# Staggering the two token halves from the first feed-forward to the second router

**Profiler page.** One profiled execution on the slowest core, in us unless ns is written; L12 is line 12 of the kernel. 1 busy time (PEld: TensorE's weight loads), 2 busy tenths in 40 slices (PEclk: granted clock), 3 DMA queues, 4 the chain that ended last, 5 costly groups with the idle time before them and its releaser, 6 DMA issues. The chain is left out here.

```text
span 539.2 us, 6784 instructions
## 1 busy us (share of the span) xinstructions
PE 441.3 (82%) x2316; PEld 362.0 (67%) x2316; DVE 324.3 (60%) x588; ACT 216.3 (40%) x401; POOL 198.0 (37%) x173
## 2 busy tenths in 40 slices
PE   0899729999999999999999447349999998879910
PEld 0444328878888888888888423248889897768800
DVE  4799982825544435555433789863896575555516
ACT  1301036433433434544332376234232387667700
POOL 3399721013333333233322000030000677777435
PEclk9999959999999999999999777858999999898965
DMA  8800020055424324243110481020000479998584
GB/s 297 319 2 0 1 59 1 1 155 191 122 87 134 114 92 137 83 123 108 40 39 1 186 308 33 1 78 0 2 1 0 128 251 269 279 297 267 166 263 152
DMA packets 23482, 64.53 MB, mean 120 GB/s; under 512 B 3586, under 2 KB 10891, under 8 KB 22488
## 3 DMA queue, kind: packets, MB, share of 16 engines
q1 hardware_dynamic: 19512, 55.78, 32.1%
q0 software_dynamic: 3072, 8.12, 4.7%
q10 hardware_dynamic: 864, 0.19, 0.2%
HBM read 53.80 MB, written 10.55 MB: 119 GB/s over the span
## 5 line engine op out<-in xcount | busy, mean ns | idle before, releaser
L513 POOL TENSOR_TENSOR SGW<-SGF,CWB 128x512 f32<-128x512 f32 x44 | 60.2, 1368 | 148.3 <-ACT SGF L533 115.0
L688 PE MATMUL PS<-XHI,WHI 128*128 128x512 f32 x200 | 79.0, 395 | 1.7 <-DVE HF L586 1.3
L688 PE MATMUL PS<-XLO,WHI 128*128 128x512 f32 x200 | 78.6, 393 | 0.0
L688 PE MATMUL PS<-XHI,WLO 128*128 128x512 f32 x200 | 78.1, 390 | 0.0
L539 ACT ACTIVATE HHI<-HF 128x512 fp32r<-128x512 f32 x50 | 31.6, 632 | 106.9 <-DVE HF L586 78.6
L586 DVE TENSOR_TENSOR HF<-SGW,PS 128x512 f32<-128x512 f32 x44 | 30.3, 688 | 73.4 <-POOL SGW L513 73.4
L1055 POOL DMA_INDIRECT XG<-xn_rows,SRC x32 | 33.2, 1036 | 65.2 <-DVEq L1296 55.7
L701 PE MATMUL PS<-WHI,HLO 128*128 128x256 f32 x200 | 56.6, 283 | 0.0
L701 PE MATMUL PS<-WLO,HHI 128*128 128x256 f32 x200 | 56.6, 283 | 0.0
L701 PE MATMUL PS<-WHI,HHI 128*128 128x256 f32 x200 | 56.5, 283 | 0.0
L593 DVE TENSOR_TENSOR HLO<-HF,HHI 128x512 fp32r<-128x512 f32 x50 | 34.5, 691 | 28.6 <-ACT HHI L539 27.9
(11 more groups left out here) (224 smaller groups left out, 951.4 us busy)
## 6 DMA issues: line engine op xcount, KB each, us to landing
W<-in_w SPq DMA_DIRECT2D x24, 704.0 KB, 5.9
WRAW<-in_wall SPq DMA_DIRECT2D x25, 384.0 KB, 4.4
CWB<-cw_rows SPq DMA_DIRECT2D x8, 512.0 KB, 3.8
y_rows<-ZR SPq DMA_DIRECT2D x8, 512.0 KB, 5.4
SWRAW<-in_swall SPq DMA_DIRECT2D x1, 2304.0 KB, 11.0
TOEP<-in_toep SPq DMA_DIRECT2D x4, 512.0 KB, 11.0
CWB<-cw_rows SPq DMA_DIRECT2D x4, 448.0 KB, 3.7
CWB<-cw_rows SPq DMA_DIRECT2D x4, 384.0 KB, 3.7
```

Source lines behind the costliest of these rows:

```text
L513: nc.gpsimd.tensor_tensor(SGW[:, n % 2, :], SGF[:, n % 2, :], CWB[:, y % CWR, h * HT:(h + 1) * HT], ALU.mult).then_inc(f_weighted, 1)
L688: last = nc.tensor.matmul(PS[:, bank, :], w[:, n // 2 % WCH, at:at + P], a[:, k, tokens(n), :].rearrange("p b t -> p (b t)"), start=(m == ...
```

**Starting point.**

| what | value |
|---|---|
| median of three timed runs | 539.69 us (537.8 to 542.15) |
| the profiled execution's own time | 540.99 us |
| its span in the trace | 539.2 us |
| PE, busy share of the span | 82% |
| PEld | 67% |
| DVE | 60% |
| ACT | 40% |
| POOL | 37% |

**Reference program.**

```python
x = x + _L0_xattn_ref(ctx, ctx, _layernorm(x), ssm_kernel, D, 8)        # long convolution
x = x + _L0_ffn_ref(_layernorm(x), gate_w, w1, w2, shared_w1, shared_w2)
#   16 experts of 176 hidden columns, top 6, plus a shared expert of 352;
#   "combine" is zero where an expert isn't chosen:
#   silu(x @ gate) * (x @ up) for every expert, times combine, @ down
x = x + _L1_xattn_ref(8, 128, 256, time_decay, time_first, _layernorm(x), ctx)
#   WKV: a scan over the 128 tokens of each sequence and channel
x = x + _L1_ffn_ref(_layernorm(x), w_norm, w_router, w_gate, w_up, w_down,
                    sw_gate, sw_up, sw_down, w_shared_gate)
#   RMS norm, 32 experts of 176 columns, top 4, at most 128 tokens for each expert,
#   plus sigmoid(x @ w_shared_gate) * (a shared expert of 704 columns)
```

**Modification.** The three code blocks become one. The units are ordered by half: 0 to 24 are the 25 chunks of half 0, 25 to 49 those of half 1, 50 to 55 the shared expert's six chunks for half 0, and 56 to 61 for half 1. The WKV, the norms and the router of half 0 are put between the units of half 1 of the first feed-forward; those of half 1 between and behind units 50 to 55. Every unit now loads, rounds and takes the rest of its own chunk (the shared chunks are appended to the same array and ring), and the broadcast routing factors are loaded by half. Router and softmax of the first feed-forward stand ahead of unit 0. From unit 52 on GpSimd takes the weights' rests, from unit 50 on also the hidden rows' rests. For half 0 the WKV's sums of denominator and numerator are two VectorE additions instead of identity matmuls. The RMS norm's root is taken together with the layer norm's. The zero rows are written during units 6 to 21. The arrays of the WKV hold one half and share memory with the experts' buffers; the experts' rounded weights go into the chunk ring.

The diff, cut to the order of the work on each engine and the new functions:

```diff
-NU = 2 * NCH
+NUB = 2 * NCH
+NU = NUB + 2 * NSC
+NSRC = NCH + NSC
+NR = 2 * (NCH - NSH)
+POOLED = NUB + 2
...
-        def place(n):
-            return n // 2, n % 2
+        def place(n):
+            if n < NUB:
+                return n // NCH, n % NCH
+            return (n - NUB) // NSC, (n - NUB) % NSC
...
+                for n in range(NU):
+                    if n + 2 >= NSH + 2 and n + 2 < NU and routed_unit(n + 2) is not None:
+                        spread(n + 2)
+                    if n + RAW + 2 < NU:
+                        load_chunk(n + RAW + 2)
+                    if 6 <= n < 22:
+                        sp.dma_start(z[n - 6], ZR[:, :]).then_inc(zero_rows, 16)
+                    if 24 <= n < 24 + WR // 2:
+                        g = n - 24
+                        sp.dma_start(W1_1[:, 2 * g:2 * g + 2, :, :], w1_1[:, 2 * g:2 * g + 2, :, :]).then_inc(ring_w1[g], 16)
+                    if NUB + 4 <= n < NUB + 4 + WR2 // 4:
+                        q = n - NUB - 4
+                        sp.wait_ge(f_hid, NUB)
+                        sp.wait_ge(f_weighted, NR)
+                        sp.dma_start(W2_1[:, 4 * q:4 * q + 4, :, :],
+                                     w2_1[:, 4 * q:4 * q + 4, :, :]).then_inc(ring_w2[q], 16)
+                    if n == 49:
+                        rows_out(0)
+                rows_out(1)
...
+                for n in range(NUB):
+                    if routed_unit(n) is not None:
+                        weighted(n)
+                    if n == 47:
+                        gp.wait_ge(c_back, 2)
+                        nc.gpsimd.memset(STEP[:, :, :, 0:1], HIGH).then_inc(c_pad, 1)
+                for n in range(NUB, NUB + NSC):
+                    chunk_rest(n + 2)
+                    hidden_rest(n)
+                    if n == NUB + 1:
+                        plain(0)
+                plain(1)
+                for n in range(NUB + NSC, NU):
+                    if n + 2 < NU:
+                        chunk_rest(n + 2)
+                    hidden_rest(n)
                 gp.wait_ge(tables_ok, 1)
-                gp.wait_ge(d_rows, 16)
...
+                def reciprocals(h):
+                    for u in (2 * h, 2 * h + 1):
+                        act.wait_ge(c_den[h], u % KT + 1)
+                        den = side(u) if h else unit(EE, u)
+                        nc.scalar.activation(unit(GUESS, u), den, ACT.Ln).then_inc(c_ln, 1)
+                    for u in (2 * h, 2 * h + 1):
+                        act.wait_ge(c_ln, u + 1)
+                        nc.scalar.activation(unit(GUESS, u), unit(GUESS, u), ACT.Exp, scale=-1.0).then_inc(c_guess, 1)
...
+                act.wait_ge(f_shifted, 1)
+                nc.scalar.activation(EX0[:, :, :], SH0[:, :, :], ACT.Exp).then_inc(f_exp, 1)
+                for n in range(NUB):
                     if n >= 1:
-                        shared_round(n - 1)
+                        round_hidden(n - 1)
+                        round_chunk(n + 2)
                     if n == 2:
-                        act.wait_ge(d_shifted, 1)
-                        nc.scalar.activation(EX[:, :, :], SH[:, :, :], ACT.Exp).then_inc(d_exp, 1)
-                        nc.scalar.activation(SIG[:, :], lg[:, :, E1], ACT.Exp, scale=-1.0).then_inc(d_exp, 1)
-                    shared_silu(n)
-                    if n in (6, 7):
-                        round_weights(n - 6)
-                shared_round(NS - 1)
+                        act.wait_ge(f_cwtp, 1)
+                        for q in range(2):
+                            nc.scalar.activation(CWT[:, q * HT:(q + 1) * HT], PS[0:E0, b_side + q, :],
+                                                 ACT.Copy).then_inc(f_cwt, 1)
+                    silu_step(n)
+                    if n == 28:
+                        c_deviation(0)
+                    if n == 30:
+                        steps_out(0)
+                        steps_out(1)
+                    if n == 31:
+                        gap_parts(0)
+                    if n == 32:
+                        gap_parts(1)
+                    if n == 33:
+                        raised(0)
+                    if n == 34:
+                        factors(0)
+                    if n == 35:
+                        raised(1)
+                    if n == 37:
+                        factors(1)
+                    if n == 41:
+                        reciprocals(0)
+                    if n == 47:
+                        d_deviation(0)
+                    if n == 49:
+                        d_features_out(0)
+                for n in (50, 51):
+                    round_hidden(n - 1)
+                    round_chunk(n + 2)
+                    silu_step(n)
+                logits_out(0)
+                c_deviation(1)
+                round_hidden(51)
+                round_chunk(54)
+                silu_step(52)
+                steps_out(2)
+                steps_out(3)
+                round_hidden(52)
+                round_chunk(55)
+                silu_step(53)
+                gap_parts(2)
+                gap_parts(3)
+                round_hidden(53)
+                round_chunk(56)
+                raised(2)
+                factors(2)
+                raised(3)
+                factors(3)
+                softmax_powers(0)
+                silu_step(54)
+                silu_step(55)
+                round_hidden(54)
+                round_hidden(55)
+                round_chunk(57)
+                reciprocals(1)
+                d_deviation(1)
+                d_features_out(1)
+                logits_out(1)
+                softmax_powers(1)
+                for n in range(56, NU):
+                    if n > 56:
+                        round_hidden(n - 1)
+                    if n + 2 < NU:
+                        round_chunk(n + 2)
+                    silu_step(n)
+                    if n == NU - 1:
+                        round_weights(0)
+                round_hidden(NU - 1)
+                round_weights(1)
...
+                def weights_sum(u):
+                    dve.wait_ge(c_exp, 3 * u + 2)
+                    v_link(nc.vector.tensor_tensor(VB[:, u % KT, :, :], E2B[:, u % KT, :, :], values(u), ALU.mult))
+                    nc.vector.tensor_tensor_scan(unit(BB, u), unit(E1B, u), unit(E2B, u), 0.0,
+                                                 ALU.mult, ALU.add).then_inc(c_bb, 1)
+                def values_sum(u):
+                    v_do(nc.vector.tensor_tensor_scan(unit(AA, u), unit(E1B, u), unit(VB, u), 0.0, ALU.mult, ALU.add))
+                    dve.wait_ge(c_exp, 3 * u + 3)
+                    v_link(nc.vector.tensor_tensor(VE[:, u % KT, :, :], EE[:, u % KT, :, :], values(u), ALU.mult))
+                    nc.vector.engine_nop().then_inc(c_ve, 1)
+                def both_parts(u):
+                    dve.wait_ge(c_bb, u + 1)
+                    nc.vector.tensor_tensor(EE[:, u % KT, :, 1:], EE[:, u % KT, :, 1:], BB[:, u % KT, :, 0:P - 1],
+                                            ALU.add).then_inc(c_den[0], 1)
+                    nc.vector.tensor_tensor(VE[:, u % KT, :, 1:], VE[:, u % KT, :, 1:], AA[:, u % KT, :, 0:P - 1],
+                                            ALU.add).then_inc(c_num[0], 1)
...
+                def d_input(h):
+                    dve.wait_ge(d_std, h + 1)
+                    if h:
+                        dve.wait_ge(d_plain, 4)
+                    v_link(nc.vector.reciprocal(R2[:, :, half(h)], S2[:, :, half(h)]))
+                    v_do(nc.vector.tensor_tensor(RATIO[:, half(h)], R2[:, 1, half(h)], S2[:, 0, half(h)], ALU.mult))
+                    for i in range(4 * h, 4 * h + 4):
+                        v_do(nc.vector.tensor_scalar(INP[:, i % 4, :], X[:, i, :], MV[:, i, 0:1], R2[:, 0, i:i + 1],
+                                                     ALU.subtract, ALU.mult))
+                    v_sync()
+                def d_normal(h):
+                    for i in range(4 * h, 4 * h + 4):
+                        v_do(nc.vector.scalar_tensor_tensor(XN[:, i, :], INP[:, i % 4, :], RATIO[:, i:i + 1],
+                                                            NORM_W[:, :], ALU.mult, ALU.mult))
+                    v_sync()
+                    nc.vector.engine_nop().then_inc(d_xn, 1)
...
+                largest0()
+                softmax0()
+                for n in range(NUB):
                     if n >= 1:
+                        hidden_rest(n - 1)
+                    if EARLY <= n + 2 < POOLED:
+                        chunk_rest(n + 2)
+                    hidden(n)
+                    if n == 0:
+                        choose0()
+                    if n == 26:
+                        add_units(0)
+                    if n == 27:
+                        half_statistics(0, f_added)
+                        c_variance(0)
+                    if n == 28:
+                        c_rows(0)
+                    if n == 30:
```

(263 more changed lines are left out.)

1067 lines of the change are left out of this document (404 added, 663 removed).

**Forecast.** TensorE was taken to bound the first feed-forward's units; the 63 + 64 = 127 us behind them were to become 55 + 39 + 3 + 8 = 105, giving 519 us, 507 to 532 in 8 of 10 cases.

**Outcome.** Slower: a run takes 1.6% more time than it did.

The changed kernel takes 549.41 us (median of four runs, 547.77 to 550.37) against 540.73 us for the kernel before in the same comparison: a ratio of 1.0164 with a 95% interval of 1.0112 to 1.0217, so it is slower. The profiled execution after took 549.5 us, its span is 547.6 us (539.2 before).

The account below looks back on a forecast made before the run.

Parts of the forecast that it names:

- Units bound by TensorE, with room on VectorE (48%) and ScalarE (42%): First feed-forward's units: TensorE is busy for the whole of 150 to 250 us, VectorE 48% and ScalarE 42%.
- 8 us of new stalls in the 50 units: First feed-forward: rounding each unit's own chunk, table loads between Silus and the early router add 8 us.
- 55 us from unit 50 to unit 56: Half 1's WKV, norms and router: half the vector work but the same hand-overs and table loads, 55 us against 63.
- The six units come free: Shared units 50 to 55, about 25 us of TensorE's work, fit inside half 1's serial stretch at no cost.
- 39 us and 3 for the clock to the first expert's rows: Behind unit 56: half 1's expert choice, positions and one-hot rounds outlast six units, 39 us against 64; colder clock adds 3.
- The strongest way to the other side: Inserted work holds ScalarE's and VectorE's queues; TensorE waits about 1.3 us in most of units 2 to 49; some 548 us.

**Why the prediction was wrong.**

The prediction was 519 us, faster; the kernel takes 549.4 us against 540.7, slower by 1.6%. The main cause: half 0's WKV and norms, put between units 25 to 49 (half 1's part of the first feed-forward), made those units take 128.1 us instead of 107.8. ScalarE's table loads and VectorE's chunk rests (the subtractions that give the rest parts of a chunk of weights, 25 in these units in place of 16) delayed the hidden rows and half 0's own results that TensorE waits for. With half 0's table loads left out and the chunk rests cut to 64 of their 768 columns, the same units took 112.4 us with TensorE busy throughout, and the span of the kernel was 526.6 us, 21 us shorter than the changed kernel's (part of that, some 4 us, lies in units 5 to 25). It is also 12.6 us shorter than the old one's, but the old kernel does all of its rests and table loads, so that isn't a gain to be had as it stands.

The prediction's sum was 105 us for the new stalls, the chain and the tail, in place of 127; measured are 134.6 (27.7 + 58.2 + 48.7), in place of 126.9. Point by point, in its terms:

- "Units bound by TensorE, with room on VectorE (48%) and ScalarE (42%)": right for the kernel before. In units 25 to 49 the change raises VectorE from 51 to 93 us of 128 and ScalarE from 43 to 77. The room by the mean was there; what was missing was room within one unit.
- "8 us of new stalls in the 50 units": this is the step that failed. Measured from the start to the end of unit 49: 27.7 us (325.8 against 298.1). Of these, 5.8 us stand ahead of unit 0: in the chain of waits the first router, now ahead of it, takes 5.07 us for 32 small matmuls; before, they stood behind unit 1 and took 3.6 us, and units 0 to 5 now take 1.3 us less. 2.9 us lie in units 5 to 25, where Silu, weighting on GpSimd, the hidden product on VectorE and two roundings on ScalarE formed a loop of 4.32 us beside TensorE's 4.18; with Silu put ahead of the roundings these units took 85.1 us. 20.3 us lie in units 25 to 49: 7.0 went with the table loads alone, 7.8 with the chunk rests alone and 15.7 with both; the 4.6 that stayed are TensorE's own (half 0's small matmuls, and unit 50's gate and up, 2.75 us, in the place of one down of 1.43).
- "55 us from unit 50 to unit 56", against 63 from the last unit to the first shared one in the kernel before: measured 62.5 us, and 58.2 from the end of unit 49, which answers to the 63. What was expected to halve did not: with units 50 to 55 moved behind it, the chain of half 1 alone took 49.6 us, against 62.8 for both halves in the kernel before. VectorE is busy for 65% of it and was for 83%. That one engine has less to do while another is waited for, with two channel groups in place of four, is the reading of the traces; no run tried it.
- "The six units come free": right for two thirds. They lengthen the chain by 8.6 us and take 24.5 us away behind it; left behind the chain, they made the span 14.8 us longer (2.0 of them ahead of unit 0, where nothing differs).
- "39 us and 3 for the clock to the first expert's rows": measured 48.7 us. With GpSimd's subtractions in the shared units cut to 64 columns it was 43.6 us: VectorE's operations with both inputs in SBUF, the large on-chip memory, wait beside GpSimd's (those of 128x128 took 0.29 us alone and up to 1.8 beside them). Another 5.0 us at the end have no TensorE work left to hide the fetching of the first rows; the clock's part is right: after the wait, with a granted clock of 0.56 on the mean of 380 to 390 us, 12 matmuls take 5.07 us, and 2.75 later.
- "The strongest way to the other side", queues held up by the inserted work, with 548 us: the mechanism is what happened. That its number lies within 1.4 us of the measured one is luck: it put about 1.3 us on most units and expected little from the tail, but units 5 to 49 grew by 23.2 us, 0.5 us a unit, and the chain and the tail behind them gained 20.0 us. All ways of being slower had been given 0.06.

How one insertion becomes a wait of TensorE is seen at the end of unit 41, where the logarithms and exponentials of half 0's reciprocals stand between two Silus. ScalarE and then TensorE in the changed kernel:

```profile
274.41 0.58 ACT L773 ACTIVATE SGF<-PS 128x512 f32<-128x512 f32 x1
275.01 1.28 ACT L818 ACT_TABLE_LOAD   x1
276.30 1.16 ACT L818 ACTIVATE AREA<-AREA 128x512 f32<-128x512 f32 x2
277.48 1.28 ACT L821 ACT_TABLE_LOAD   x1
278.77 1.15 ACT L821 ACTIVATE AREA<-AREA 128x512 f32<-128x512 f32 x2
279.83 0.61 ACT L779 ACTIVATE HHI<-HF 128x512 fp32r<-128x512 f32 x1
280.35 0.83 ACT L764 ACTIVATE WHI<-WRAW 128x768 fp32r<-128x768 f32 x1
281.19 1.28 ACT L773 ACT_TABLE_LOAD   x1
282.49 0.60 ACT L773 ACTIVATE SGF<-PS 128x512 f32<-128x512 f32 x1
```

```profile
285.35 0.47 PE L1422 MATMUL PS<-XHI,WHI 128*128 128x512 f32 x1 [2.44 <-DVE HF L998]
```

From one Silu to the next 8.1 us pass, 3.84 of them for three table loads; behind the second, GpSimd's weighting and VectorE's hidden product still have to run before TensorE's next gate matmul, which waits 2.44 us. The time lost is more than the wait: behind it, from 286.4 to 289.8 us, the granted TensorE clock is 0.50, and the unit's 12 gate and up matmuls take 4.55 us instead of 2.91. A clock of 0.51 (317.1 to 320.5 us) also follows the wait of 2.5 us for half 0's features; with both cuts made, there was no wait and the clock was 1.00 throughout.

One of the three loads stands between Ln and Exp. The Trainium skill, "ScalarE: Activation LUTs", section "Table sets: the hidden batching unit", says that one set holds both ln and exp. The WKV of the kernel before asks for a table set by name and has no load between its Ln and Exp in the trace; the changed kernel has one, of 1.28 us, so the trace of before agrees that the load can be spared, but no run here tried it in the changed kernel.

What stays open: how much of the 5.8 us ahead of unit 0 could be had back was not tried, and the reading of it is the trace's alone. So is that of the 5 us at the first expert's rows. Nor was it tried how much of the 7.8 us is the chunk rests' own work, and how much their waiting beside GpSimd (seven of the 25 took 2.05 us, the others 0.95).

**What to carry to other kernels.**

Work put beside a bound engine is paid for by the other engines' time within one step, not by their mean: here TensorE's step was 4.18 us, VectorE's mean 48%, and pieces of up to 6 us on ScalarE and a chunk rest in each unit on VectorE still came through to TensorE. Before hiding a serial chain by splitting it, ask how much shorter half of it is: half the tokens kept 79% of the time. And where a prediction names a way in which it may fail that needs only one engine's queue, price it unit by unit from the trace before it is given a small chance.

**What the runs showed of the hardware.**

VectorE's operations with two inputs in SBUF, the large on-chip memory, take much longer when a GpSimd operation is already running beside them: a chunk's rest took 2.05 us at 270.46, where a weighting had begun at 269.99, against 0.96 alone, and 128x128 operations 1.4 and 1.8 us against 0.29. The hidden product, with one input in PSUM, where TensorE writes, took at most 0.69 us, beside GpSimd's operations too. Where the rest came first it kept its 0.96 us (at 144.34), and GpSimd took 1.58 us for the weighting that began at 144.87, against 1.30 without a rest beside it. The Trainium skill, "SBUF — State Buffer", section "Who interferes with whom", says that an operation of VectorE with two SBUF inputs contends with a GpSimd operation that reads SBUF; the trace agrees. A subtraction cut from 768 to 64 columns took 0.22 us alone, but 1.3 us in each of the six cases in units 25 to 49 in which it ran beside a weighting, so its mean there was 0.48 us: cutting the columns cuts the operation's own time and leaves its wait.
